# Handing the two inputs over transposed, and moving zeros, rounding remainders and a product to other engines and memories

**Trace summary.** The page is one execution under the profiler, slowest core; times in us unless marked ns, Lnnn a source line. Parts: engine busy times, 40 slices in busy tenths (PEclk is TensorE's granted clock), DMA queues, the critical chain, the costliest instruction groups (busy, mean ns, idle before and its releaser), DMA issues.

```text
span 232.1 us, 4679 instructions
## 1 busy us (share of the span) xinstructions
PE 181.4 (78%) x1504; PEld 138.4 (60%) x1504; DVE 173.2 (75%) x453; ACT 158.8 (68%) x318; POOL 149.4 (64%) x183
## 2 busy tenths in 40 slices
PE   0667655967696997868777979974799999999952
PEld 0545534846465766646676756853567868885831
DVE  4699999997697895446987795999868567746831
ACT  8897999795697799998525934672456665646531
POOL 1747579978099799999964365452475656647570
PEclk9997999797999799796555779999999999999997
DMA  6940150505015000000000233304041272145401
GB/s 209 346 177 1 47 82 12 88 10 89 4 20 77 4 4 3 3 3 0 1 6 0 88 99 93 90 7 137 22 138 69 64 214 90 54 140 156 150 8 45
DMA packets 29768, 16.54 MB, mean 71 GB/s; under 512 B 18784, under 2 KB 25072, under 8 KB 29744
## 3 DMA queue, kind: packets, MB, share of 16 engines
q1 hardware_dynamic: 29744, 16.25, 25.7%
HBM read 12.90 MB, written 1.18 MB: 61 GB/s over the span
## 4 chain that ended last, share of the span: by engine, by line
PE 32%; DVE 27%; POOL 18%; issue 8%; DMA 6%; ACT 4%; SPq 2%; POOLq 1%; DVEq 0%; ACTq 0%
PE ps L1158 7%; POOL shared L514 6%; PE ps L1159 6%; PE ps L1160 6%; DVE G L956 3%; DVE mx L826 3%; POOL Gl L539 3%; POOL rs L470 3%; PE ps L1082 2%; DVE U L949 2%; PE ps L1204 2%; PE ps L1056 2%; DVE yt L844 2%; POOL rstd L521 1%; DMA QM<-stq 1%
## 5 line engine op out<-in xcount | busy, mean ns | idle before, releaser
L539 POOL TENSOR_TENSOR Gl<-G,Gh 128x512 fp32r<-128x512 f32 x36 | 51.9, 1447 | 41.7 <-ACT Gh L697 37.3
L514 POOL TENSOR_TENSOR shared<-shared 128x1024 f16<-128x1024 f32 x16 | 34.0, 2129 | 8.2 <-ACT shared L642 8.1
L697 ACT CAST Gh<-G 128x512 fp32r<-128x512 f32 x36 | 22.2, 618 | 23.5 <-DVE G L956 19.5
L949 DVE SCALAR_TENSOR_TENSOR U<-ps,pb,sil 128x512 f32<-128x512 f32 x32 | 23.8, 745 | 17.1 <-POOL Gl L539 13.3
L685 ACT ACTIVATE sil<-ps,pb 128x512 f32<-128x512 f32 x36 | 24.7, 687 | 17.3 <-PE ps L1160 15.0
L956 DVE TENSOR_TENSOR G<-W,U 128x512 f32<-128x512 f32 x32 | 30.2, 945 | 4.1 <-DMA W<-c_rows 2.9
L826 DVE TENSOR_REDUCE mx<-ps 128x8 f32<-128x512 f32 x32 | 20.9, 689 | 6.0 <-PE ps L1056 5.7
L634 ACT ACTIVATE shared<-ps 128x512 f32<-128x512 f32 x32 | 17.7, 593 | 4.6 <-PE ps L1082 3.2
L1158 PE MATMUL ps<-x2h,w3h 128*128 128x512 f32 x36 | 14.7, 407 | 5.5 <-DVE U L949 3.9
L470 POOL TENSOR_TENSOR rs<-rt 128x256 f32<-128x256 f32 x16 | 11.6, 727 | 10.4 <-DVE rt L791 10.2
L1158 PE MATMUL ps<-Gh,w2h 128*128 128x512 f32 x36 | 15.0, 417 | 2.8 <-POOL Gl L539 2.8
(11 more groups left out here) (130 smaller groups left out, 559.8 us busy)
## 6 DMA issues: line engine op xcount, KB each, us to landing
W<-c_rows SPq DMA_DIRECT2D x64, 128.0 KB, 2.9
QM<-stq SPq DMA_DIRECT2D x16, 128.0 KB, 3.7
shared<-in_w SPq DMA_DIRECT2D x3, 576.0 KB, 6.5
xs<-in_x SPq DMA_DIRECT2D x4, 256.0 KB, 5.9
cs<-in_ctx SPq DMA_DIRECT2D x4, 256.0 KB, 4.2
out<-ob SPq DMA_DIRECT2D x4, 256.0 KB, 3.0
pa<-in_a SPq DMA_DIRECT2D x1, 512.0 KB, 4.8
QM<-mneg SPq DMA_DIRECT2D x16, 4.0 KB, 1.8
```

Of the source, the lines that this page charges most:

```text
L514: g_.tensor_tensor(Pl[:, i % 2], P32[:, i % 2], Ph[:, i % RP], ALU.subtract).then_inc(pl_ready, 1)
L539: g_.tensor_tensor(Gl[:, u % 2], G32[:, u % 2], Gh[:, u % 3].bitcast(F32), ALU.subtract) \
L697: a_.copy(Gh[:, u % 3], G32[:, u % 2]).then_inc(gh_ready, 1)
L949: v_.scalar_tensor_tensor(out=dst[:, u % 2], in0=bank(pair_of(u)[0] + 1), scalar=pb[:, B_B3 + j:B_B3 + j + 1], in1=sil[:, u % 2], op0=ALU. ...
```

**Old kernel.**

| what | value |
|---|---|
| time, median of 3 runs | 234.5 us (233.96 to 234.9) |
| the profiled execution | 233.9 us, span 232.1 us |
| mean granted TensorE clock | 0.898 of full speed |
| busy: TensorE, VectorE, ScalarE, GpSimd | 181.4, 173.2, 158.8, 149.4 us |
| 12 to 42 us: the same four | 19.27, 28.08, 27.73, 20.42 of 30 us |
| 80 to 103 us | 18.89, 14.25, 22.14, 21.04 of 23 us |
| 128 to 173 us | 37.64, 37.47, 25.01, 21.47 of 45 us |
| 173 to 215 us | 41.80, 27.85, 25.08, 26.24 of 42 us |
| chain that ended last, by engine | PE 32%, DVE 27%, POOL 18%, issue 8%, DMA 6%, ACT 4% |

**Computes.**

```python
# x, ctx_1024: (32, 64, 128) float32; 16 heads of 8; 16 experts, two of them per token
xn = layernorm(x)
q, k = rope(xn @ Wq.T), rope(ctx_1024 @ Wk.T)       # rotation of neighbouring pairs
v = ctx_1024 @ Wv.T
y = softmax(q k.T / sqrt(8)) v                      # per batch row and head
x = x + y @ Wo.T
z = layernorm(x)
p = softmax(z @ gate_w.T)                           # group-limited top 2 of 16 -> combine
h = silu(z @ We1[e] + be1[e]) * (z @ We3[e] + be3[e])
x = x + sum_e combine[e] * (h @ We2[e] + be2[e])
x = x + (silu(z @ ws1 + bs1) * (z @ ws3 + bs3)) @ ws2 + bs2
```

**Change tried.**

`x` and `context` are also handed over transposed by the host; the context's transposed tile is padded to 192 columns (batch row 0, zeros, batch row 1). The matmuls of `project` take them directly: the functions `norm`, `turn_tile` and `store_turned` go away, and so does the context's untransposed load. Wq is centred once by a matmul with `center`, so that the mean of x drops out, and `rotate` multiplies q by the norm factor: four VectorE instructions of 128 columns instead of two of 256. The padded context puts v into PSUM in block layout, so that `hi_values` and `lo_values` are one instruction of 128 x 256 each instead of two of 64 x 128. Projection results rotate through four PSUM banks instead of two. `zero_qm` goes away: the three buffers of `QM` are zeroed by six DMAs of 1 MiB each from a zeroed part of `stk`, on the queue of the loads, and `store_stacks` of tile 8, which overwrites the source, waits for them. `x2f` and its copy go away, and `lo_x2` is now on VectorE and reads PSUM. The product `U` stays in PSUM, in the bank of its own input, so that `up` waits for G instead of U before it writes that bank again. All lags but those of `lo_x2` (five less) and of the dropped functions are two less.

```diff
+            def load_tiles(g):
+
+                slot = g % CR * TG
+                if g >= CR:
+                    sp.wait_ge(qkv_done, (g - CR + 1) * TG)
+                sp.dma_start(cT[:, slot:slot + TG], cT_v[g]).then_inc(loaded_c[g], 16)
+                sp.dma_start(xT[:, slot:slot + TG], xT_v[g]).then_inc(loaded_xT[g], 16)
+
+            sp.dma_start(pa[:, A_Q:A_T], pack_a[:, A_Q:A_T]).then_inc(loaded_q, 16)
+            sp.dma_start(xs[:, 0:TG], x_v[0]).then_inc(loaded_x[0], 16)
+            sp.dma_start(pa[:, 0:A_Q], pack_a[:, 0:A_Q]).then_inc(loaded_a, 16)
+            load_tiles(0)
+            sp.dma_start(pa[:, A_T:A_N], pack_a[:, A_T:A_N]).then_inc(loaded_t, 16)
+            load_tiles(1)
             for g in range(1, G):
-                sp.dma_start(xs[:, g * TG:(g + 1) * TG, :], x_v[g]).then_inc(loaded_x[g], 16)
...
             for n, w in enumerate((w1, w3, w2)):
                 sp.dma_start(wraw[n], w).then_inc(loaded_w[n], 16)
             sp.dma_start(b2[:], pack_k).then_inc(loaded_k, 16)
...
-            load_c(2)
-            load_c(3)
+            sp.wait_ge(zeros_ready, 1)
+            half = NS * TG * BT // 2
+            for q in range(QR):
+                for h in range(2):
+                    sp.dma_start(QM[:, q, half * h:half * h + half].rearrange("p m h q -> p (m h q)"),
+                                 stk[:, 2:4].rearrange("p g s m -> p (g s m)")).then_inc(qm_zero[q], 16)
+                if CR + q < G:
+                    load_tiles(CR + q)
...
             a_ = nc.scalar
-            a_.memzero(Vh[:].rearrange("p t n w -> p (t n w)").bitcast(F32)).then_inc(vh_zero, 1)
-            a_.memzero(Vl[:].rearrange("p t n w -> p (t n w)").bitcast(F32)).then_inc(vl_zero, 1)
-            act.wait_ge(loaded_a, 16)
+            a_.memzero(stk[:, 2:4].rearrange("p g s m -> p (g s m)").bitcast(F32)).then_inc(zeros_ready, 1)
+            a_.memzero(Vh_all[:].bitcast(F32)).then_inc(vh_zero, 1)
+            a_.memzero(Vl_all[:].bitcast(F32)).then_inc(vl_zero, 1)
+            act.wait_ge(centered, 1)
+            a_.copy(wqc[:], bank(4)[:, 0:C]).then_inc(wqc_ready, 1)
...
             def store_stacks(i):
                 act.wait_ge(stackT_done, i + 1)
+                if i == 2 * TG:
+                    for q in range(QR):
+                        act.wait_ge(qm_zero[q], 16 * 2)
                 g, c = i // TG, slice(P * (i % TG), P * (i % TG) + P)
                 src = bank(4 + i % 2).bitcast(F16).rearrange("p (k s m) -> p k s m", k=2, s=NS)
...
             def store_x2(i):
                 act.wait_ge(xT_done, i + 1)
-                if i >= RB:
-                    act.wait_ge(x2l_ready, i - RB + 1)
-                a_.copy(x2f[:, i % RB], bank(3 if i < own_x else 5)[:, 0:P]).then_inc(x2f_ready, 1)
-                act.wait_ge(x2f_ready, i + 1)
-                a_.copy(x2h[:, P * i:P * i + P], x2f[:, i % RB]).then_inc(x2h_ready, 1)
+                a_.copy(x2h[:, P * i:P * i + P], bank(3 if i < own_x else 5)[:, 0:P]).then_inc(x2h_ready, 1)
...
             def rotate(i):
                 dve.wait_ge(qkv_done, i + 1)
                 if i >= 2:
                     dve.wait_ge(rs_ready, i - 1)
                 if i == 0:
-                    dve.wait_ge(loaded_a, 16)
-                qk = bank(2 + i % 2)[:, 0:2 * C]
-                v_.tensor_tensor(rt[:, i % 2, 0], qk, cos, ALU.mult).then_inc(rot_done, 1)
-                swapped = qk.rearrange("p (m w) -> p m w", w=2)[:, :, ::-1]
-                v_.tensor_tensor(rt[:, i % 2, 1].rearrange("p (m w) -> p m w", w=2), swapped,
-                                 sin.rearrange("p (m w) -> p m w", w=2), ALU.mult).then_inc(rot_done, 1)
+                    dve.wait_ge(loaded_t, 16)
+                if i % TG == 0:
+                    dve.wait_ge(rstds, i // TG + 1)
+                q, k = (bank(i % PB)[:, C * n:C * n + C] for n in range(2))
+                swapped = lambda a: a.rearrange("p (m w) -> p m w", w=2)[:, :, ::-1]
+                pairs = lambda a: a.rearrange("p (m w) -> p m w", w=2)
+                own = rstd[:, i:i + 1]
+                v_.tensor_tensor(rt[:, i % 2, 0, C:2 * C], k, cos, ALU.mult)
+                v_.tensor_tensor(pairs(rt[:, i % 2, 1, C:2 * C]), swapped(k), pairs(sin), ALU.mult)
+                v_.scalar_tensor_tensor(out=rt[:, i % 2, 0, 0:C], in0=q, scalar=own, in1=cos,
+                                        op0=ALU.mult, op1=ALU.mult).then_inc(rot_done, 1)
+                v_.scalar_tensor_tensor(out=pairs(rt[:, i % 2, 1, 0:C]), in0=swapped(q), scalar=own,
+                                        in1=pairs(sin), op0=ALU.mult, op1=ALU.mult).then_inc(rot_done, 1)
...
             def hi_values(i):
                 dve.wait_ge(qkv_done, i + 1)
                 if i == 0:
                     dve.wait_ge(vh_zero, 1 + BT)
-                for b in range(BT):
-                    rows = slice(S * b, S * b + S)
-                    src = bank(2 + i % 2)[rows, 2 * C:3 * C].rearrange("p (n h w) -> p n h w", h=2, w=D)
-                    dst = Vh[rows, i].rearrange("p n (b h w) -> p n b h w", b=BT, w=VW)
-                    v_.tensor_copy(dst[:, :, b, :, 0:D], src).then_inc(vh_ready, 1)
+                src = bank(i % PB)[:, 2 * C:4 * C].rearrange("p (b h w) -> p b h w", b=BT, w=D)
+                v_.tensor_copy(Vh[:, i, :, :, 0:D], src).then_inc(vh_ready, 1)
             def lo_values(i):
-                dve.wait_ge(vh_ready, BT * (i + 1))
+                dve.wait_ge(vh_ready, i + 1)
                 if i == 0:
                     dve.wait_ge(vl_zero, 1)
-                for b in range(BT):
-                    rows = slice(S * b, S * b + S)
-                    src = bank(2 + i % 2)[rows, 2 * C:3 * C].rearrange("p (n h w) -> p n h w", h=2, w=D)
-                    hi = Vh[rows, i].rearrange("p n (b h w) -> p n b h w", b=BT, w=VW)
-                    lo = Vl[rows, i].rearrange("p n (b h w) -> p n b h w", b=BT, w=VW)
-                    v_.tensor_tensor(lo[:, :, b, :, 0:D], src, hi[:, :, b, :, 0:D], ALU.subtract) \
-                      .then_inc(vl_ready, 1)
+                src = bank(i % PB)[:, 2 * C:4 * C].rearrange("p (b h w) -> p b h w", b=BT, w=D)
+                v_.tensor_tensor(Vl[:, i, :, :, 0:D], src, Vh[:, i, :, :, 0:D], ALU.subtract).then_inc(vl_ready, 1)
...
+            def lo_x2(i):
+
+                dve.wait_ge(x2h_ready, i + 1)
+                c = slice(P * i, P * i + P)
+                v_.tensor_tensor(x2l[:, c], bank(3 if i < own_x else 5)[:, 0:P], x2h[:, c].bitcast(F32),
+                                 ALU.subtract).then_inc(x2l_ready, 1)
...
-                dst = G32 if j == JE else U
-                v_.scalar_tensor_tensor(out=dst[:, u % 2], in0=bank(pair_of(u)[0] + 1),
+                h3 = bank(pair_of(u)[0] + 1)
+                v_.scalar_tensor_tensor(out=G32[:, u % 2] if j == JE else h3, in0=h3,
                                         scalar=pb[:, B_B3 + j:B_B3 + j + 1], in1=sil[:, u % 2],
-                                        op0=ALU.add, op1=ALU.mult).then_inc(U_ready, 1)
+                                        op0=ALU.add, op1=ALU.mult).then_inc(G_ready if j == JE else U_ready, 1)
                 if j < JE:
-                    dve.wait_ge(U_ready, u + 1)
+                    dve.wait_ge(U_ready, experts_to[u])
                     v = n * JE + j
                     dve.wait_ge(spread_done[v % WR], 16 * (P // I) * (v // WR + 1))
-                    v_.tensor_tensor(G32[:, u % 2], W[:, v % WR], U[:, u % 2], ALU.mult).then_inc(G_ready, 1)
...
-            def turn_tile(i):
-
-                pe.wait_ge(xh_ready, i + 1)
+            pe.wait_ge(loaded_q, 16)
+            t_.matmul(bank(4)[:, 0:C], center, wq, start=True, stop=True).then_inc(centered, 1)
+
+            def project(i):
+
                 if i == 0:
                     pe.wait_ge(loaded_a, 16)
                 if i % TG == 0:
                     pe.wait_ge(loaded_c[i // TG], 16)
-                if i >= 2:
-                    pe.wait_ge(xcT_ready, i - 1)
-                t_.transpose(bank(i % 2)[:, 0:P], xh[:, i % 2], ident)
-                t_.transpose(bank(i % 2)[:, P:2 * P], cs[:, i % (CR * TG)], ident).then_inc(T_done, 1)
-
-            def project(i):
-
-                pe.wait_ge(xcT_ready, i + 1)
-                if i >= 2:
-                    pe.wait_ge(rot_done, 2 * (i - 1))
-                    pe.wait_ge(vl_ready, BT * (i - 1))
-                t_.matmul(bank(2 + i % 2)[:, 0:C], xcT[:, i % 2, 0:P], wq, start=True, stop=True)
-                t_.matmul(bank(2 + i % 2)[:, C:3 * C], xcT[:, i % 2, P:2 * P], wkv, start=True, stop=True) \
-                  .then_inc(qkv_done, 1)
+                    pe.wait_ge(loaded_xT[i // TG], 16)
+                if i >= PB:
+                    pe.wait_ge(rot_done, 2 * (i - PB + 1))
+                    pe.wait_ge(vl_ready, i - PB + 1)
+                o = bank(i % PB)
+                ctx = cT[:, i % (CR * TG)]
```

(124 more changed lines are left out.)

21 lines of the change are left out of this document (3 added, 18 removed).

**Forecast.** The prediction saw three stages with different limits: VectorE from 12 to 42 us, GpSimd from 80 to 103, VectorE in the chain from 128 to 173. Gains of 4.5 + 3 + 2, about 10 us, gave 224.5 us, range 217 to 231.

**After the run.** Faster: a run takes 4.4% less time than it did.

The changed kernel takes 224.3 us (median of 4 runs, 223.0 to 228.3) against 234.2 us: a ratio of 0.956, 95% interval 0.950 to 0.961. The profiled execution took 224.5 us with a span of 222.6 us, 9.5 us less than the 232.1 us before.

The account below looks back on a forecast made before the run.

Parts of the forecast that it names:

- VectorE's tile in the first stage: First stage, 12 to 42 us: VectorE's tile falls from about 2.4 to 2.0 us, some 6 us less over 15 tiles.
- The start: Start of the first stage: the first projection, at 8.8 us in the chain, may come 2 us sooner.
- What was given back: End of first stage: queued zeros end near 36 us, first maxima start near 41 instead of 44; 4 to 5 us remain.
- The rate of the zeros: DMA queue, first stage: 6.3 MB of zeros with about 6 MB of loads move at 346 GB/s at best.
- The slower side of the forecast: First stage: zeros at only 177 GB/s end near 53 us, maxima start 10 us late, about 239 us; slower 0.07.
- x2l: GpSimd's chain, 80 to 103 us: seven or eight tiles without this 0.46 us remainder give 3 us; ScalarE can follow.
- U in PSUM: Expert stage, 128 to 173 us: VectorE's product of W and U falls from 0.95 to about 0.75 us, worth 2 us.
- 4.5 + 3 + 2: Gains in us of the first stage, GpSimd's chain from 80 to 103 us, and 128 to 173 us: together about 10.

**Why the prediction was right in the time, and where its steps missed.**

The main cause of the 9.9 us is that work left the engine that set the pace in two stages. Of the 9.5 us between the two spans, 3.6 were there when GpSimd began the remainders of the probabilities of tile 5: they come from the first stage, where VectorE's work on a tile shrank from 2.45 to 1.70 us. Another 3.6 came between tile 5 and tile 15, because GpSimd no longer makes x2l, the rounding remainder of the second norm's output: 34.2 us instead of 37.8 for ten steps. With x2l alone put back on GpSimd the step went from 3.42 to 3.82 us again, and the kernel took 227.6 us, beside 236.0 us of the kernel before in the same runs; against the changed kernel's ratio that is about 2.9 us. Then 0.5 came in the routing, 1.6 in the expert stage and 0.2 at the end.

This split is read from one execution of each kernel. Kernels with the changed first stage and the zeros on the queue as in the changed kernel began tile 5 at 71.4 to 73.8 us, so the first share is uncertain by more than 1 us. With x2l and the product U both put back, what is left took 3.0% less than before (2.0 to 4.0%), about 7 us of 234 and more than the traces give the first stage. The first stage was not taken apart further: no run puts VectorE's longer tile back alone, and that it made the lead is read from the traces.

- **VectorE's tile in the first stage: right cause, too small.** The prediction added durations and came to 2.0 us a tile; the tiles follow each other at 1.70 us, since instructions overlap at their ends (the durations add up to 2.08). With the zeros made by ScalarE in its steps, ScalarE busy 28.9 of 34 us, VectorE's tiles still came at 1.70 us up to tile 10, so this pace is not owed to a freer ScalarE. From tile 0 to tile 11 this saved 8.4 us (29.0 against 20.6), where 6 were forecast for fifteen tiles.
- **The start: wrong side.** The first projection was said to come 2 us sooner than at 8.8 us. It came at 8.9, and VectorE's first v conversion 2.7 us later than before: VectorE takes the norm statistics of the second group ahead of the first rotation, and that group of x, now queued behind two groups of transposed inputs, landed at 11.9 us.
- **What was given back: right size at the first maxima, half of the cause.** The zeros on the DMA queue were expected to end near 36 us and to leave the first maxima near 41 us; they landed by 38.0 us, and the maxima came at 41.9, 2.8 us sooner than before. The sum took 4.5 us for this stage, which does not follow from 41 against 44; 3.0 us were there at the turn of the maxima. With the zeros made by ScalarE ahead of its steps the maxima came at 39.8 us, so the zeros held them for 2.1 us. Behind them stood GpSimd, which the prediction did not name in this stage: in that kernel TensorE waited 5.7 us for it between 24 and 56 us. With the zeros sent later, so that the first load of the query operand landed at 35.7 us instead of 41.4, the maxima came at 42.3 us, behind a wait of 2.3 us for GpSimd and a granted clock of 0.56 to 0.59. With 2.6 us more of GpSimd's work in the changed kernel they came at 44.0 us, of which an estimated 1.8 us is TensorE's lower clock (a tile in 3.07 us instead of 1.64). The limits of the load and of GpSimd lie about 2 us apart, so that removing one gives little. With the zeros back in ScalarE's steps the kernel took 223.2 us: moving them gained nothing that shows.
- **The rate of the zeros: better than feared.** The slower side of the forecast rested on 177 GB/s; the slices after show up to 417 GB/s. That side was also added up unevenly: with the zeros 17 us later (53 against 36 us), the maxima would by its own reckoning have come 14 us late, not 10. The Trainium skill (DMA: Bandwidth & Descriptors, "Where 436 GB/s comes from") gives 435 GB/s as the ceiling of this path; the trace stays just below it.
- **x2l: right, slightly low.** 3 us forecast for seven or eight tiles; 3.6 on GpSimd's chain, in nine steps that got 0.40 us shorter, and ScalarE, busy 26.0 of the 28 us from 73 to 101, kept up.
- **U in PSUM: right in the cause, wrong in where it pays.** For the product of W and U 0.75 us was forecast, and 0.69 measured against 0.95. The expert stage was to gain 2 us, all of it before 173 us, with the rest unchanged. Between the two traces 1.6 us show: TensorE's clock, 0.50 from 158 to 161 us, cost the changed kernel's profiled execution most of another 1.6 us, and against four other kernels with U in PSUM and x2l on VectorE it is 3.2. The later half was not unchanged: at a granted clock of 1.00 in both, from the seventeenth gating to the last took 44.8 us before and 43.6 after. With U back in SBUF as well as x2l on GpSimd the product took 0.96 us and the kernel 229.3 us.
- **Why the total held:** 4.5 + 3 + 2 was forecast, which is 9.5 and was taken as 10; 3.6 + 3.6 + 1.6 and 0.7 of small change came. The start was missed by nearly 5 us to the bad side, the tile's pace by some 4 us to the good side, and the two nearly cancel. That the time came within 0.2 us is in this part luck.

How far a lead of the first stage reaches the end stays partly open: with the zeros made by ScalarE ahead of its steps and 2.9 us more lead at the turn of the maxima, the kernel took 223.5 us, which is not to be told from 224.3.

**What to carry to other kernels.**

Take the pace of a tile from the distance between starts of the same instruction, not from the sum of durations: before, the two were close (2.45 and 2.50 us), after they were not (1.70 and 2.08). When the limiting engine gets shorter work, ask which engine has the next largest sum in the same stretch: here GpSimd was busy 21 of 22 us and stood only 2 us behind the limit that was in view. A two-tensor product on VectorE next to GpSimd work is worth a PSUM operand: both instructions got shorter, the product from 0.95 to 0.69 us and GpSimd's remainder from 1.45 to 1.29. When a step comes later or earlier than its waits explain, look at TensorE's granted clock in that stretch first.

**What the runs showed of the hardware that was not expected.**

An earlier start can be lost to TensorE's clock: with the zeros made by ScalarE ahead of its steps, the pass of scores began 2 us sooner (55.5 against 57.5 us) but ran at 1.10 instead of 0.68 us a step under a granted clock of 0.50 from 57 to 63 us, against 1.00, and GpSimd began the remainders of tile 5 no sooner (73.2 against 73.0 us). A wait of TensorE (1.9 us) stood shortly before the fall here, as one of 5.0 us did where GpSimd's extra work delayed the maxima, and one of 2.0 us before the 1.6 us that the changed kernel's profiled execution lost in the expert stage. And the queue moved zeros from SBUF to SBUF, in rows of 8 KB a partition and mixed with loads, at up to 417 GB/s, above the 346 GB/s of the loads before.
